# Attention rebuilt with float32r value weighting, a streamed bias, and the next head's first scores ahead of each step's scores

### What does this kernel compute?

```python
q, k, v = heads(x @ w_q + b_q), heads(x @ w_k + b_k), heads(x @ w_v + b_v)
bias = (dist_bias[dist_idx] + dir_bias[dir_idx]).transpose(2, 0, 1)
scores = einsum('bhid,bhjd->bhij', q, k) / sqrt(DK)
ctx = einsum('bhij,bhjd->bhid', softmax(scores + bias), v)
attn_out = layer_norm(ctx @ w_o + b_o + x, ln1_g, ln1_b)
out = layer_norm(gelu(attn_out @ w1 + b1) @ w2 + b2 + attn_out, ln2_g, ln2_b)
```

### What was edited?

The product with the values is no longer one float32 matmul pair but three float32r passes: high probabilities with high and with low values, low probabilities with high values. ScalarE copies each step's exponentials to a rounded high part, and GpSimd subtracts to get the low part; the values are split once an image. Products with the values lag the scores by three steps. The bias is loaded head by head into three buffers. The parts of q and k are made for a pair of heads at once, and six DMAs of a function `pack` place a head's parts into its slot, which the head two before has to have left. The first scores use all 128 rows, and VectorE takes the maximum of a row's 900 in one instruction. In most steps the first scores of the next head go ahead of the step's own scores on TensorE, and their maximum ahead of the step's bias add on VectorE. The core of the diff (declarations, the split of the values and the start of the first image are left out):

```diff
-        RING = 4
-        bias = sb("bias", [TILE, NH, WINDOW])
+        PROJECTIONS = 2 * PAIRS
+        FULL_RING, HI_RING, LO_RING = 3, 4, 3
+        BIAS_RING = 3
...
+        PROJECTIONS = 2 * PAIRS
+        FULL_RING, HI_RING, LO_RING = 3, 4, 3
+        BIAS_RING = 3
+        BASE = 8
+        bias = sb("bias", [TILE, BIAS_RING, WINDOW])
         w_qk = sb("w_qk", [P, 2, 2, KC, P], F32R)
+        probs = sb("probs", [TILE, FULL_RING, S])
+        p_hi = sb("p_hi", [TILE, HI_RING, S], F32R)
+        p_lo = sb("p_lo", [TILE, LO_RING, S], F32R)
+        qk_f = sb("qk_f", [P, 2, S])
+        qk_hi = sb("qk_hi", [P, 2, S], F32R)
+        qk_lo = sb("qk_lo", [P, 2, S], F32R)
...
-        FIRST = [[(N, N, N), (N, 0, N), (N, 1, N), (2, N, 3), (N, 4, N), (5, N, 6), (N, 7, N), (N, N, N)],
-                 [(N, N, N), (N, N, N), (N, 0, N), (1, N, N), (2, N, 3), (4, N, 5), (6, N, 7), (N, N, N)]]
-        FIRST_V = [[], [], [0, 1], [2, 3], [4, 5], [6, 7], [], []]
-        TURN_V = 6
-        WEIGHED = [[0, 1, 1, 1, 1, 1, 1, 2], [1, 0, 1, 1, 1, 1, 1, 2]]
+        PROJECT = {(0, 0): (0, 1), (0, 1): (1, 1), (1, 7): (0, 2), (2, 0): (1, 2), (3, 7): (0, 3), (4, 0): (1, 3),
+                   (7, 0): (0, PAIRS), (7, 2): (1, PAIRS)}
+        SPLIT = {(0, 3): 1, (2, 3): 2, (4, 3): 3, (7, 4): PAIRS}
+        SEVEN = [((0,), ()), ((1,), ()), ((2,), ()), ((3,), ()), ((4,), ()), ((5,), (6,)), ((7,), ()), ((), ())]
+        SIX = [((), ()), ((0,), ()), ((1,), (2,)), ((3,), ()), ((4,), (5,)), ((6,), ()), ((7,), ()), ((), ())]
+        FIVE = [((), ()), ((), ()), ((0,), (1,)), ((2,), (3,)), ((4,), (5,)), ((6,), ()), ((7,), ()), ((), ())]
+        NONE = [((), ())] * TILES
+        FIRST = [FIVE, SEVEN, SIX, SEVEN, SIX, SEVEN, SEVEN, NONE]
+        LAG = 3
+        FIRST_V = [[], [0], [1], [2, 3], [4], [5, 6], [7], []]
+        FIRST_V0 = [[], [], [], [], [0], [1, 2], [3, 4], [5, 6, 7]]
+        TAKE_V = [[], [], [0, 1, 2], [3], [4], [5], [6], [7]]
+        TAKE_V0 = [[t] for t in range(TILES)]
...
+                def load_bias(h):
+                    for a in range(ROWS):
+                        o = (ROWS - 1 - a) * GRID
+                        sp.dma_start(bias[a * GRID:(a + 1) * GRID, h % BIAS_RING, :], dram["skew"][h, :, o:o + WINDOW])\
+                          .then_inc(bias_landed[h % BIAS_RING], 16)
+                def pack(b, h):
+                    s, r, c = h % 2, DK * (h % 2), h // 2
+                    sp.wait_ge(pair_hi, b * PROJECTIONS + (2 * c + 2))
+                    sp.wait_ge(pair_lo, b * PROJECTIONS + (2 * c + 2))
+                    for to, what, i in ((k_hilo[0:DK, s], qk_hi, 1), (k_hilo[DK:P, s], qk_lo, 1),
+                                        (q_hi2[0:DK, s, 0:S], qk_hi, 0), (q_hi2[DK:P, s, 0:S], qk_hi, 0),
+                                        (k_hi1[0:DK, s], qk_hi, 1), (q_lom[0:DK, s, 0:S], qk_lo, 0)):
+                        sp.dma_start(to.bitcast(F32), what[r:r + DK, i].bitcast(F32)).then_inc(packed[s], 16)
...
+                    for h in range(NH):
+                        if h + 1 < NH:
+                            if h == 0:
+                                sp.wait_ge(scores_ready, b * STEPS)
+                            else:
+                                sp.wait_ge(scores_ready, b * STEPS + TILES * h)
+                            pack(b, h + 1)
+                        if 0 < h < NH - 2 or has_next and h:
+                            sp.wait_ge(biased, b * STEPS + TILES * h)
+                            load_bias({NH - 2: 2, NH - 1: 0}.get(h, h + 2))
+                        if h in (0, 2):
+                            sp.wait_ge(qk_ready, b * PROJECTIONS + (h + 4))
+                            load_pair(h // 2 + 2)
...
+                def lower_pair(b, c):
+                    for i in range(2):
+                        pool.wait_ge(pair_hi, b * PROJECTIONS + (2 * c + i + 1))
+                        nc.gpsimd.tensor_tensor(qk_lo[:, i], qk_f[:, i], qk_hi[:, i].bitcast(F32),
+                                                ALU.subtract).then_inc(pair_lo, 1)
...
+                def lower_probs(b, h, t):
+                    s, m = TILES * h + t, tile_rows(t)
+                    pool.wait_ge(upper_done, b * STEPS + (s + 1))
+                    pool.wait_ge(pv_done, b * STEPS + (s - LO_RING + 1 + BASE))
+                    nc.gpsimd.tensor_tensor(p_lo[0:m, s % LO_RING], probs[0:m, s % FULL_RING],
+                                            p_hi[0:m, s % HI_RING].bitcast(F32), ALU.subtract).then_inc(lower_done, 1)
...
+                            lower_probs(b, h, t)
+                            c = SPLIT.get((h, t))
+                            if c is not None and c < PAIRS:
+                                lower_pair(b, c)
+                            elif c is not None and has_next:
+                                lower_pair(b + 1, 0)
+                            if has_next and h == 5 and t < KC:
+                                lower_x(b, t)
...
+                def upper_pair(b, c):
+                    if b is not 0 or c:
+                        act.wait_ge(packed[1], b * (PAIRS * 96) + c * 96)
+                    for i in range(2):
+                        act.wait_ge(qk_staged, b * PROJECTIONS + (2 * c + i + 1))
+                        nc.scalar.activation(qk_hi[:, i], qk_f[:, i], ACT.Copy).then_inc(pair_hi, 1)
...
                 def exponentials(b, h, t):
+                    s, m = TILES * h + t, tile_rows(t)
+                    act.wait_ge(biased, b * STEPS + (s + 1))
+                    a = probs[0:m, s % FULL_RING]
                     nc.scalar.activation(a, a, ACT.Exp).then_inc(exped, 1)
+                    act.wait_ge(pv_done, b * STEPS + (s - HI_RING + 1 + BASE))
+                    act.wait_ge(exped, b * STEPS + (s + 1))
+                    nc.scalar.activation(p_hi[0:m, s % HI_RING], a, ACT.Copy).then_inc(upper_done, 1)
...
                 def first_max(b, h, t):
+                    if t == 0:
+                        loads = len(range(h % BIAS_RING, NH, BIAS_RING))
+                        dve.wait_ge(bias_landed[h % BIAS_RING], b * (loads * ROWS * 16) + (h // BIAS_RING + 1) * ROWS * 16)
                     top = (SHIFTS - ROWS + 1 - ROWS * t) * GRID + GRID - 1
-                    for n in range(2):
-                        dve.wait_ge(first_ready, b * (2 * STEPS) + (2 * (TILES * h + t) + n + 1))
-                        dve.sem_inc(first_seen, 1)
-                        nc.vector.tensor_tensor_reduce(s1[0:TILE, n, 0:HALF], s1[0:TILE, n, 0:HALF], window(h, TILE, top)[:, n],
-                                                       1.0, -3e38, ALU.add, ALU.max, half_maxima[:, n, t:t + 1]).then_inc(maxed, 1)
-                def join_max(b, h):
-                    dve.wait_ge(maxed, b * (2 * STEPS) + 2 * TILES * (h + 1))
...
                 def add_bias(b, h, t):
                     s, m = TILES * h + t, tile_rows(t)
+                    dve.wait_ge(scores_ready, b * STEPS + (s + 1))
+                    dve.wait_ge(lower_done, b * STEPS + (s - FULL_RING + 1 + BASE))
                     top = ROWS * (TILES - 1 - t) * GRID + S - 1
+                    nc.vector.tensor_tensor(halves(probs[0:m, s % FULL_RING, :]), st[s % 2][0:m, :, 0:HALF], window(h, m, top),
                                             ALU.add).then_inc(biased, 1)
...
-                            before, after, between = FIRST[projected(h) is not None][t] if h + 1 < NH else (N, N, N)
-                            if before is not N:
-                                first_max(b, h + 1, before)
+                            before, after = FIRST[h][t]
+                            for i in before:
+                                first_max(b, h + 1, i)
                             add_bias(b, h, t)
+                            for i in after:
+                                first_max(b, h + 1, i)
                             if t == TILES - 1 and h + 1 < NH:
                                 spread_max(b, h + 1)
...
                 def first_scores(b, h, t):
                     s = h % 2
                     if t == 0:
+                        pe.wait_ge(packed[s], b * (PAIRS * 96) + (h // 2 + 1) * 96)
+                        pe.wait_ge(qk_staged, b * PROJECTIONS + min(2 * ((h + 1) // 2 + 1), PROJECTIONS))
                         if h:
+                            pe.wait_ge(max_spread, b * NH + h)
+                    else:
+                        pe.wait_ge(maxed, b * STEPS + (TILES * h + t))
                     for n in range(2):
+                        mm = nc.tensor.matmul(s1[0:TILE, n, 0:HALF], q_hi2[:, s, t * TILE:(t + 1) * TILE],
+                                              k_hilo[:, s, n * HALF:(n + 1) * HALF], start=True, stop=True)
+                    mm.then_inc(first_ready, 1)
...
                 def scores(b, h, t):
                     s, m, i = h % 2, tile_rows(t), TILES * h + t
+                    if i < 2:
```

(216 more changed lines are left out.)

136 lines of the change are left out of this document (48 added, 88 removed).

### What did one profiled run look like?

The page is one execution under the profiler, slowest core; times in us unless marked ns, Lnnn a source line. Parts: engine busy times, 40 slices in busy tenths (PEclk is TensorE's granted clock), DMA queues, the critical chain, the costliest instruction groups (busy, mean ns, idle before and its releaser), DMA issues. The chain is left out here.

```text
span 3920.0 us, 47489 instructions
## 1 busy us (share of the span) xinstructions
PE 3669.2 (94%) x15250; PEld 2493.1 (64%) x15250; DVE 1969.6 (50%) x4148; ACT 1380.0 (35%) x1859; POOL 899.1 (23%) x632
## 2 busy tenths in 40 slices
PE   1699999999999999999999967999999999999998
PEld 0455554555555555545555536888888888888887
DVE  1276456565574664664655644443443444344343
ACT  1144344344343443443443433332332233233222
POOL 0012012112111121121111114333334333333331
PEclk9899999999999999999999988999999999999999
DMA  4401000010010010010100032111111111111110
GB/s 122 107 19 38 27 29 30 26 48 22 27 37 19 27 40 27 19 40 27 48 17 18 20 94 76 39 38 45 30 41 42 37 38 38 45 30 43 44 33 16
DMA packets 81248, 153.15 MB, mean 39 GB/s; under 512 B 23532, under 2 KB 48364, under 8 KB 75892
## 3 DMA queue, kind: packets, MB, share of 16 engines
q1 hardware_dynamic: 75312, 131.95, 11.9%
q10 hardware_dynamic: 5776, 19.17, 1.8%
HBM read 115.13 MB, written 35.96 MB: 39 GB/s over the span
## 5 line engine op out<-in xcount | busy, mean ns | idle before, releaser
L595 PE MATMUL ct<-probs,v 120*65 120x450 f32 (+1 forms) x2048 | 887.0, 549 | 4.8 <-ACT ctx_sb L389 4.8
L383 ACT ACTIVATE probs<-probs 120x900 f32<-120x900 f32 (+1 forms) x512 | 488.3, 954 | 1061.0 <-DVE probs L464 1058.9
L464 DVE TENSOR_TENSOR probs<-st,bias 120x900 f32<-120x900 f32 (+1 forms) x512 | 555.9, 1092 | 529.2 <-PE st L583 525.3
L442 DVE CUSTOM_DVE_ANT_0 s<-s,bias 120x450 f32<-120x450 f32 x1024 | 622.5, 649 | 157.4 <-PE s L557 153.2
L323 POOL TENSOR_TENSOR q_lom<-q_f,q_hi 64x900 fp32r<-64x900 f32 x64 | 134.7, 2105 | 1937.6 <-ACT k_hi L373 1937.6
L987 DVE TENSOR_TENSOR h_lo<-g,h_hi 128x360 fp32r<-128x360 f32 x320 | 190.8, 596 | 747.1 <-ACT h_hi L914 747.1
L909 ACT ACTIVATE g<-h_ps,b_col 128x360 f32<-128x360 f32 x320 | 179.9, 562 | 1022.5 <-PE h_ps L1090 1022.5
L595 PEld LDWEIGHTS ct<-probs,v 120*65 120x65 f32 (+1 forms) x2048 | 252.3, 136 | 343.9 <-issue 314.5
L1090 PE MATMUL h_ps<-parts_hi,w_hi 128*128 128x360 f32 x1280 | 418.1, 327 | 4.9 <-issue 4.9
L1090 PE MATMUL h_ps<-parts_hi,w_lo 128*128 128x360 f32 x1280 | 419.0, 327 | 0.0
L1090 PE MATMUL h_ps<-parts_lo,w_hi 128*128 128x360 f32 x1280 | 416.7, 326 | 0.0
(11 more groups left out here) (97 smaller groups left out, 4708.5 us busy)
## 6 DMA issues: line engine op xcount, KB each, us to landing
w_qk<-qk_weights SPq DMA_DIRECT2D x32, 1024.0 KB, 5.0
x_lo<-x_t SPq DMA_DIRECT2D x32, 450.0 KB, 6.5
ctx<-ctx_sb ACTq DMA_DIRECT2D x64, 225.0 KB
res<-x SPq DMA_DIRECT2D x20, 720.0 KB, 5.8
c_raw<-ctx SPq DMA_DIRECT2D x80, 180.0 KB, 2.3
c_inv<-inverse SPq DMA_DIRECT2D x160, 90.0 KB, 2.7
out<-res SPq DMA_DIRECT2D x20, 720.0 KB, 4.7
bias<-skew SPq DMA_DIRECT2D x4, 1687.5 KB, 27.4
```

Of the source, the lines that this page charges most:

```text
L383: nc.scalar.activation(a, a, ACT.Exp).then_inc(exped, 1)
L442: nc.vector.tensor_tensor_reduce(s1[0:TILE, n, 0:HALF], s1[0:TILE, n, 0:HALF], window(h, TILE, top)[:, n], 1.0, -3e38, ALU.add, ALU.max, h ...
L464: nc.vector.tensor_tensor(halves(probs[0:m, s % RING, :]), st[s % 2][0:m, :, 0:HALF], window(h, m, top), ALU.add).then_inc(biased, 1)
L595: mm = nc.tensor.matmul(ct[0:DK + 1, n, 0:HALF], v[0:m, t, h], probs[0:m, i % RING, n * HALF:(n + 1) * HALF], start=(t == 0), stop=(t == T ...
```

### How long did it take before?

| what | value |
|---|---|
| time, median of 3 runs | 3927.83 us (3925.87 to 3927.95) |
| span of the profiled execution | 3920.0 us |
| TensorE clock granted, mean over the span | 0.985 |
| busy, share of the span: PE, DVE, ACT, POOL | 94%, 50%, 35%, 23% |
| PE busy in the 400 us from 800 us | 394.84 us |
| DVE, ACT and POOL busy in the same 400 us | 254.06, 172.45, 69.44 us |
| DMA share in the same 400 us | 0.10 |
| last store of the attention's context is issued at | 2319.2 us |

### Did it help?

Slower: a run takes 8.6% more time than it did.

The changed kernel takes 4263.27 us (median of 4 runs, 4256.29 to 4272.56), against 3926.85 us before: the ratio is 1.0862, with a 95% interval of 1.0847 to 1.0878. It is slower by 336 us.

The account below looks back on a forecast made before the run. The prediction took TensorE to bound attention (busy 394.84 of 400 us); savings of 215 us against 188 us of added gaps gave about -27 us, and with a lean to the fast side 3885 us, range 3790 to 3985.

Parts of the forecast that it names:

- The saving: TensorE in attention: three float32r passes replace the float32 value product, 0.35 us a step shorter; about 200 us over 512 steps.
- one wait less in the first scores: TensorE's first scores in attention: one wait fewer may add 0.05 us a step to the saving.
- the step that failed: First scores on TensorE: one wait less, perhaps 0.05 us a step gained; no gap between adjacent first scores was counted.
- The 15 us at the start: Kernel start: VectorE no longer waits for loads of the whole bias, which landed in 27.4 us; 15 us saved.
- The stops for the packing: First scores in four heads of eight: TensorE stands some 4.4 us for six DMAs of 6 us; 140 us added.
- The prediction's way to end slower: Attention: packing takes 9 us, not 6, and the low-part chain lags in most heads; some 110 us more gaps, 4000 us.
- the sum: Whole kernel: savings and added gaps together, -215 + 188, about -27 us.
- The waits of projections for the spread of the maximum: Two projections an image wait for add and spread, 2 us x 16 = 32 us added.
- GpSimd's low parts: GpSimd in attention, 2.1 us a step and more where it splits pairs and x: perhaps 2 us an image, 16 us.
- The other engines catch up during the gaps: Attention: engines other than TensorE catch up while it stands, so the forecast leans a little further to the fast side.

### Why was the prediction wrong?

**The main cause.** TensorE, the engine that bounds attention, saves 226 us of work and then stands idle for 484 us more and runs part of its work at half clock for about 82 us more: -226 + 484 + 82 = 340 us, by which attention became longer; the whole kernel lost 336 us. Two waits of the first scores make most of the idle time: 244 us for the DMAs that pack a head's parts of q and k, and 174 us for the maximum of the first scores just before. With the packing of six heads of eight left out the kernel took 4038 us; with the maximum taken over 64 of 900 columns, 4135 us; with both, 3878 us, which is below the 3927 us before. No run that leaves nothing out came below the time before: the nearest, in which the first scores wait only for the four transfers that they read, took 4175 us.

**The saving, forecast at 200 us: right in size, in part by luck.** It was put together from 0.35 us a step for the passes and 0.05 us for one wait less in the first scores. Three float32r passes take the place of a float32 product in 1.25 us a step instead of 1.66, which is 0.41 us or 210 us in all, and with the two waits out of the way TensorE is busy for 226 us less than before. The one wait less did not come; there were many more, as the step that failed shows.

**The 15 us at the start: not there.** The first head's context is stored at 217.6 us before and 218.5 us after.

**The stops for the packing, forecast at 32 x 4.4 = 140 us: the place was right, the size wrong.** They are 32 stops of 7.1 us, 228 us, and 8 short ones of 2 us. The forecast gave the six DMAs 6 us, from loads of another kind that landed in 6.5 us at the median. But a head waits for the last of six, and the bytes of all six have to pass before it: 1.1 us after the first issue the DMA engines began to fill, then they were busy for 0.98 of the time at 206 GB/s, at which 1.38 MB take 6.7 us, and the first scores began 8.9 us after the first issue. By 842 us hardly more than these 1.38 MB had moved, so the loads of the bias issued behind them did not hold them up. With the first scores waiting only for the four DMAs that they read, each stop fell to 4.6 us and the kernel by 88 us. The prediction's way to end slower had 9 us for the packing, which is what came; it joined to it a chain of add, exponential, copy and low part that lags behind, and that did not come: TensorE waited 4.8 us for low parts in all of attention.

**The step that failed: what the new order costs between the first scores themselves.** The forecast put this wait at nothing and counted one wait less there as a gain of 0.05 us a step. It is the largest miss, 174 us, ahead of the 104 us by which the packing was put too low and the 82 us of the half clock. The change puts one set of first scores behind a step's value product and the next ahead of the following step's scores, so they stand side by side in one PSUM tile, and the second waits 1.42 us: VectorE's 1.10 us and some 0.3 us around it, which stayed when VectorE took 0.23 us and the wait was 0.54. There are 106 such waits, 150 us; with those behind value projections and others it is 121 waits, some 15 an image, and 174 us, where the kernel before had one such wait, of 17 us; in its steps other matmuls stood between. With the short maximum 99 us of it went, and the kernel fell by 128 us.

**The half clock: not in the sum.** TensorE's granted clock was 0.99 in attention before, so hardly any loss stood in its rows. In the stop that was read it fell from 1.00 to 0.50. After these 7.25 us the engine ran at 0.50 (1.2 GHz), pairs of matmuls 0.74 us apart, for 5.4 us, and then at 1.00 (2.4 GHz), 0.41 us apart. Attention's mean granted clock fell to 0.91. With both waits taken away it was 0.97, and the same matmuls took 82 us less. The Trainium skill, "TensorE: Matmul & The Clock Gate", Part 1, has it that the half clock is the default and "activity releases the throttle"; the trace agrees, with full clock back at 848.14 us after work began again at 842.76 us.

**The smaller terms.** The waits of projections for the spread of the maximum were forecast at 32 us and measured at 34.0. GpSimd's low parts were forecast at 16 us and cost 4.8. Not forecast was the wait of a head's first value product for the copy of the last head's context, 54 us against 5: in one such place the last product of the old head ended at 852.96 us, ScalarE began the copy only at 855.03 us, behind an exponential and a copy of probabilities, and TensorE waited 1.60 us. What of the change brought these waits no run shows.

**"The other engines catch up during the gaps"** was the reason given for leaning to the fast side. It was no gain: TensorE sets the time, and what the others catch up gives nothing back. A little was hidden: without the long stops, 37 us of waits for the spread of the maximum came up in their place.

What was left untried: a third slot for the packed parts, which would let the packing start a head earlier without leaving work out, and first scores that never stand side by side.

### What carries over to other kernels?

On an engine that is 97% busy, count for each new buffer when it comes free, when the last of its transfers lands, and what the engine still has to do in between; add up the bytes of all transfers that go ahead of the last one, not only the landing of one (here 1.38 MB at 206 GB/s). Write the order of the engine's work out step by step over the ends of the steps: two uses of one PSUM tile side by side cost the whole round trip through the engine that reads it, here 1.42 us for an instruction of 1.10 us. And a long stop on TensorE can cost more than its length: here 5.4 us of work behind a stop of 7.25 us ran at half clock.

### What did the hardware show that was not expected?

DMAs issued one behind another on one queue took longer and longer to issue: 0.46, 0.60, then two in 1.63, 1.10 and 1.11 us, for six copies of the same 225 KB within SBUF. The first two went out while the DMA engines still stood (4 GB/s from 834 to 835 us), the later ones while they were full, and 225 KB at 206 GB/s are 1.1 us, as long as each of the last two issues took. That an issue waits until the engines have room is an inference from these numbers, which no run tests. The Trainium skill, "DMA: Bandwidth & Descriptors", section "Issuing engines are not separate DMA queues", calls the time to initiate a DMA "usually small relative to the DMA itself"; here the six issues held the queue for 5.1 of 8.9 us. Whether a second queue would shorten that no run shows.
